# Fused cross-attention layer: the first chunk of the query and key weights loaded as two transfers of half its columns

## What was changed

Chunk 0 of `qk0` is loaded in two transfers, the first with columns 0 to 385 (key part, biases and the first 128 columns of Wqᵀ) and the second with the other 384. Each has its own semaphore. TensorE waits for the first before product 0 of that chunk and for the second before product 1. ScalarE waits for both.

```diff
+        qk_first_loaded = sem("qk_first_loaded")
...
+            def load_first_qk():
+
+                n = KW + P
+                sp.dma_start(qk[0][:, 0, 0:n], a["qk0"][0:P, 0:n]).then_inc(qk_first_loaded, 16)
+                sp.dma_start(qk[0][:, 0, n:], a["qk0"][0:P, n:]).then_inc(qk_loaded[0][0], 16)
+
...
-            load_qk(0, 0)
+            load_first_qk()
             load_x(0)
             load_qk(0, 1)
...
             def joined_weights(m, e):
 
-                pe.wait_ge(qk_loaded[m][e], 16)
+                first = (m, e) == (0, 0)
+                pe.wait_ge(qk_first_loaded if first else qk_loaded[m][e], 16)
                 for j in range(DC):
+                    if first and j == 1:
+                        pe.wait_ge(qk_loaded[m][e], 16)
...
             def bias_product(m, e):
 
                 act.wait_ge(qk_loaded[m][e], 16)
+                if (m, e) == (0, 0):
+                    act.wait_ge(qk_first_loaded, 16)
```

## What the kernel has to compute

```python
def _cma(x1, x2, ln1_g, ln1_b, ln2_g, ln2_b, Wq, bq, Wk, bk, Wv, bv, Wo, bo):
    e = Wq.shape[1]
    scale = e ** (-0.5)
    x1n = _ln(x1, ln1_g, ln1_b)
    x2n = _ln(x2, ln2_g, ln2_b)
    q = x1n @ Wq + bq
    k = x2n @ Wk + bk
    v = x2n @ Wv + bv
    attn = jax.nn.softmax(jnp.einsum('bqe,bke->bqk', q, k) * scale, axis=-1)
    ctx = jnp.einsum('bqk,bke->bqe', attn, v)
    return ctx @ Wo + bo
...
output = out_a + out_v + text
residual = output
output = _ln(output, ln_g, ln_b) @ fc_W + fc_b
return output + residual
```

## The kernel as it stood

| | |
|---|---|
| device time, three runs | 100.1, 100.23, 113.94 us; median 100.23 |
| device time of the profiled execution | 100.22 us |
| its span, slowest core | 98.3 us (cores 97.5 to 98.3) |
| granted TensorE clock, every core | 1.0 of full speed |
| PE busy | 92.5 us, 94% |
| DVE, ACT, POOL busy | 59.3, 41.6, 29.8 us |
| chain that ended last | PE 79%, DVE 8%, DMA 7% |
| load of one qk chunk | 385 KB, 10.5 us from issue to landing (median of 8) |

### Profiler output for the unedited kernel

How to read it: one execution, slowest core, us unless ns; L and a number is a source line. 1 busy time by engine, 2 the same in 40 slices (tenths; PEclk the granted TensorE clock), 3 DMA queues, 4 the chain that set the end, 5 groups by cost and what they waited for, 6 DMA issues and landing times.

```text
span 98.3 us, 1350 instructions; the slowest of 8 cores (97.5 to 98.3 us)
## 1 busy us (share of the span) xinstructions
PE 92.5 (94%) x452; PEld 73.0 (74%) x452; DVE 59.3 (60%) x128; ACT 41.6 (42%) x92; POOL 29.8 (30%) x44
## 2 busy tenths in 40 slices
PE   5993999998999999999999999999999999999990
PEld 5983688987978888765684646488878888788880
DVE  1006458595685899954329999996326656553331
ACT  5112259407088850047972996144532040642000
POOL 6001100496229192000000000001384993498000
DMA  0989989999999500000000000000000000011332
GB/s 16 299 210 324 283 262 306 331 380 299 301 348 298 208 1 0 0 7 0 0 0 0 0 0 0 0 0 0 7 0 0 0 0 0 0 54 56 113 122 92
DMA packets 4477, 10.62 MB, mean 108 GB/s; under 512 B 499, under 2 KB 755, under 8 KB 4470
## 3 DMA queue, kind: packets, MB, share of 16 engines
q1 hardware_dynamic: 4326, 10.51, 33.7%
q10 hardware_dynamic: 144, 0.02, 0.1%
HBM read 9.48 MB, written 1.05 MB: 107 GB/s over the span
## 4 chain that ended last, share of the span: by engine, by line
PE 79%; DVE 8%; DMA 7%; POOL 2%; issue 1%; ACT 0%; SPq 0%; POOLq 0%
PE prod L275 37%; PE turn L275 35%; DMA x_in<-in_x_dram 7%; DVE z1T L701 1%; DVE z L745 1%; DVE ctx_bn L737 1%; DVE x_bn L723 1%; PE turn L305 1%; PE turn L358 1%; POOL ctx_rstd L975 1%; DVE z L731 1%; PE prod L358 1%; PE prod L443 1%; PE prod L404 1%; PE turn L404 1%; PE turn L443 1%
## 5 line engine op out<-in xcount | busy, mean ns | idle before, releaser
L275 PE MATMUL prod<-qk 128*128 128x258 f32 x64 | 15.1, 384 | 1.5 <-DMA qk<-in_qk_dram 1.5
L275 PEld LDWEIGHTS prod<-qk 128*128 128x128 f32 x64 | 11.7, 190 | 3.3 <-DMA qk<-in_qk_dram 1.9
L275 PE MATMUL turn<-z1T,M 128*128 128x256 f32 (+1 forms) x72 | 12.3, 326 | 0.4 <-DVE z1T L701 0.4
L275 PEld LDWEIGHTS turn<-z1T,M 128*128 128x128 f32 x72 | 10.5, 188 | 1.8 <-issue 0.6
L954 POOL TENSOR_TENSOR row_parts<-c_row,row_parts 128x512 fp32r<-128x512 f32 x1 | 1.3, 1268 | 30.9 <-ACT row_parts L527 30.9
L957 POOL TENSOR_TENSOR u_prod<-u_prod 128x514 f32<-128x514 f32 x6 | 7.1, 1190 | 4.4 <-ACT u_prod L527 4.1
L275 PE MATMUL turn<-vo 128*128 128x512 f32 x16 | 7.3, 597 | 0.0
L527 ACT ACTIVATE z1T<-turn 128x256 fp32r<-128x256 f32 (+1 forms) x10 | 3.6, 433 | 8.4 <-PE turn L305 6.8
L275 PE MATMUL prod<-vo 128*128 128x512 f32 x16 | 7.2, 592 | 0.0
L527 ACT ACTIVATE u_prod<-qk 128x257 f32<-128x257 f32 x8 | 3.9, 522 | 6.0 <-DMA qk<-in_qk_dram 6.0
L275 PE MATMUL turn<-fc,M 128*128 128x512 f32 x24 | 6.1, 403 | 0.0
(11 more groups left out here) (119 smaller groups left out, 168.0 us busy)
## 6 DMA issues: line engine op xcount, KB each, us to landing
qk<-in_qk_dram SPq DMA_DIRECT2D x8, 385.0 KB, 10.5
vo<-in_vo_dram SPq DMA_DIRECT2D x4, 770.0 KB, 16.4
x_in<-in_x_dram SPq DMA_DIRECT2D x2, 512.0 KB, 8.5
fcW<-in_L_xattn_fc_W_dram SPq DMA_DIRECT2D x1, 1024.0 KB, 17.4
out_dram<-z SPq DMA_DIRECT2D x3, 256.0 KB, 2.1
z<-in_ctx_dram SPq DMA_DIRECT2D x1, 512.0 KB, 13.3
z<-in_fside_BxSxS_dram SPq DMA_DIRECT2D x1, 512.0 KB, 14.7
out_dram<-z SPq DMA_DIRECT2D x2, 128.0 KB, 1.7
```

Source lines behind the costliest of these rows:

```text
L275: return nc.tensor.matmul(out, l, r, start=start, stop=stop)
```

## On the chip

The edit cost 0.99% of the run time.

The change made the kernel slower: 101.16 us (four runs, 100.94 to 101.42) against 100.22 us, a ratio of 1.0099 with a 95% interval of 1.0067 to 1.0132. That is about 1%, well beyond the scatter and inside the 2% band. In some executions a core has a mean granted TensorE clock of only 0.96 to 0.98 and ends some 1 to 4 us late, so the experiments also give the "mean core" (the mean span of all cores at 0.99 or more, over all timed runs, ± one standard error over the runs), and the run of 113.94 us is in no comparison.

The account below looks back on a forecast made before the run. The prediction took the kernel's start to be bound by its loads, with x of batch 0 opening the chain. A later issue and half rows would add 0 to 1.4 us, likeliest 0.3, giving 100.5 us, range 99.9 to 101.2 us.

Parts of the forecast that it names:

- No gain from an earlier first half: Chunk 0 at TensorE: an earlier first half removes nothing, as about 0.8 us of slack was there already.
- The delay reaches the end whole: After x lands late: the likeliest 0.3 us reaches the end whole, TensorE being busy for 94% of the span after.
- The issue ahead of x: Load queue at the start: one more issue, 0.38 us, puts x at about 1.6 us; hidden if chunk 0's bytes fill the queue.
- The half rows: Chunk 0's 128 rows become 256 half rows: x 0.98 us later at 0.12 us per packet, a quarter taken, 0.25 us.
- The sum: Issue and half rows together, ahead of x: between 0 and 1.4 us added, likeliest 0.3 us.
- x as the only gate: Start of the slowest chain: batch 0's x, in flight 6.44 us, gates TensorE's run without a pause from 12.38 us.

## Afterwards

### Why the prediction was right on the path and wrong on the size

The main cause: in the change, one more transfer and half rows stand on the same queue ahead of x of batch 0 and of chunk 1, the two loads that gate TensorE's first unbroken stretch. The moments of x started at a mean of 7.13 us over the cores before and 8.19 us after, chunk 1 reached ScalarE at 8.76 and 9.61 us, TensorE's unbroken stretch began at 11.95 and 12.91 us, and the mean span of the cores grew from 97.9 to 98.9 us. With one issue of half rows, an extra issue of 8 bytes behind it, and every wait as before, the kernel stood 1.2% over the one before on its chip (interval 0.8 to 1.6%), or 0.91 us when only runs in which every core kept its clock are compared. Below, the mean core is the mean span of the cores that kept their clock.

- **No gain from an earlier first half: right.** The prediction said that TensorE was busy on ones until after chunk 0 had landed. After the change its products of chunk 0 started at 5.91 us with no wait ahead of them, though both halves had landed by 4.54 us, when ScalarE, which waits for both, ran its first product.
- **The delay reaches the end whole: right.** On the slowest cores 0.75 us at the products behind the transposes was still 0.72 us at the last products, 80 us later.
- **The issue ahead of x: mis-sized.** The prediction took the later issue as hidden if the queue was already full, and counted nothing for it in its likeliest case. x went out 0.47 us later, and with one more issue of 8 bytes alone the mean core was 0.23 us longer. The step failed because chunk 0's bytes don't cover for x: in the change chunk 0's last packet ended no later than before (3.83 against 4.04 us), yet between 3 and 5 us a core moved 219 KB of x where it had moved 390.
- **The half rows: right in size by luck.** The prediction took 0.25 us, a quarter of the mean packet price, and no row gave the quarter. Half rows in one issue cost the mean core 0.24 us. Whether that is a price of packets isn't shown. In the change it wasn't one: the queue's packets took 33.4 us on each engine before and 33.5 after, 144 more of them, and chunk 0's own 1.33 and 1.38 us. On the chip where the 0.24 us was measured no trace of the kernel before was kept; there chunk 0's packets took 1.50 us on each engine as half rows and 1.29 us as whole rows, in the run with the extra issue. The Trainium skill, page "DMA: Bandwidth & Descriptors", section "Why small descriptors are slow (HBM only)", gives a fixed overhead of about three cycles for a packet; as an estimate from that page, at its 850 MHz, the 8 added packets of an engine come to 0.03 us, and the change's totals agree with so little.
- **The sum: the term that was missing.** The prediction had 0.3 us, within bounds of 0 to 1.4 us; 0.94 us was measured. Beside the issue's 0.23 us, about 0.3 us was in no term: on one chip the change stood 0.90 us over the kernel before on the mean core, and half rows with a second transfer of only 8 bytes 0.58 us. A full second transfer costs more than the time of its issue. With chunk 0 cut into two transfers of whole rows, with no half rows at all, the mean core was 0.85 us longer; but x was issued 0.79 us later there and chunk 0 itself came late, so that run doesn't price the change's own split.
- **x as the only gate: incomplete.** The prediction followed the slowest core's chain, where x ends last. On four of the eight cores before, and on two after, chunk 1 does. With x issued ahead of the second half, its moments started at a mean of 6.66 us, earlier than in any other trace, and the mean core was still no shorter than before (+0.08 us), since chunk 1 came at 9.66 us.

Open is why x's packets follow so slowly, and how the cost divides exactly between issue, half rows and second transfer: the parts alone were timed on another chip than the pair. The same Trainium skill page, section "Why a DMA increments its semaphore by 16 and not by 1", says that a transfer runs on up to 16 engines which finish independently, and that its semaphore is full only when the last has landed. By that rule x could be late through one slow engine alone. No row here shows the single engines, but the packets speak against it: the median packet of x started 0.92 us later, and the last one ended 1.08 us later, so nearly all of the delay is in the whole of x and not in its tail.

### What to carry to other kernels

Before a load is split to let its first part be used sooner, look whether anything waited for it; here TensorE took chunk 0 up 0.8 us after it had landed (slowest core), so the split could only cost. What is issued ahead of a gating load on its queue can cost that load more than the issue time: here x was issued 0.47 us later and landed a mean of 1.06 us later. And follow the chain on several cores, as the second gate (here chunk 1) may end last on some of them and takes back what an earlier first gate gains.

### What the runs showed of the hardware

A pause of TensorE ahead of chunk 1 can have a second price, the granted clock. Timeline and windows of the change in one more execution on another chip, core 2, which ended at 100.5 us where the others ended by 99.7 (windows: PE, PEld, DVE, ACT, POOL busy, granted clock, DMA share, GB/s):

```profile
5.23 1.91 PE L282 MATMUL prod<-qk 128*128 128x258 f32 x8
10.06 2.63 PE L282 MATMUL prod<-qk 128*128 128x258 f32 x8 [2.92 <-DMA qk<-in_qk_dram]
```

```profile
8.00:10.00 2.00, 0.00 (x0) 0.00 (x0) 1.50 (x4) 0.00 (x0) 0.21 (x2) 1.00 1.01 326
10.00:12.00 2.00, 1.94 (x7) 1.67 (x8) 1.00 (x2) 0.51 (x1) 0.70 (x1) 0.83 1.00 275
12.00:14.00 2.00, 2.00 (x10) 1.75 (x9) 0.43 (x2) 0.77 (x2) 0.00 (x0) 0.50 1.01 289
14.00:16.00 2.00, 2.00 (x10) 1.74 (x9) 1.27 (x3) 1.16 (x3) 0.00 (x0) 0.82 0.93 265
```

TensorE stood idle for 2.92 us, and from 12 to 14 us its granted clock was 0.50, that is 1.2 GHz in place of 2.4; the eight products took 2.63 us in place of 2.01. By 14 to 16 us, after more work, it was back at 0.82. The Trainium skill, page "TensorE: Matmul & The Clock Gate", section "What's actually happening", says that the throttled state is the default and that activity releases it, and the rows agree so far: the clock fell behind the pause and rose again under work.

The length of the pause alone doesn't decide. In the traces six cores lost the clock, behind pauses of 2.79, 2.92 and 3.21 us and, where the second half was issued behind x, behind pauses of 1.84 to 1.85 us (on two of them with a further one of 0.19 or 0.57 us). A core of that same run kept the clock behind 3.18 us. That the longer pause makes the loss more frequent isn't shown either: on the chip of the rows above, one core in 128 of the kernel before lost the clock and four in 48 of the change, but on the chip of the main result none in the change's four runs, and on the third chip four in 112 of the kernel before. The change's usual cost is about 1%; where one core loses its clock, as in four of six runs on one chip, it is about 2%.
